# Reordering one half of a cross attention that is interleaved with a shared expert and a router

### What does this kernel compute?

```python
x = x + L0_attn_ref(layernorm(x), ...)          # 16 heads, blocks of 64

def xattn(q_in, k_in, v_in, ...):
    q, k, v = q_in @ Wq + bq, k_in @ Wk + bk, v_in @ Wv + bv
    return softmax(q @ k.T) @ v                  # 77 keys per sequence
x = x + xattn(layernorm(x), ctx, ctx)

def ffn(xt):
    scores = softmax(xt @ gate_w.T)              # 8 experts
    top_vals, top_idx = top_k(scores, 2)
    y = sum over the two chosen e of
        weight_e * ((silu(xt @ W1_e + B1_e) * (xt @ W3_e + B3_e)) @ W2_e + B2_e)
    z = (silu(xt @ sw1 + sb1) * (xt @ sw3 + sb3)) @ sw2 + sb2
    return y + z
x = x + ffn(layernorm(x))
```

### What does the change do?

TensorE's step now runs the scores of half n, then the lower product of the half three before, then the transposes of the probabilities and of half n-1's norm, the first upper product, the transposes of half n+1, the second upper product, the ranks, the gates and last the product with the values. VectorE, ScalarE and SyncE are reordered to match. The ranks move to bank 0, beside the gates, so the next scores wait for the slots. GpSimd's scatters come a half later, all eight of a half between its two roots.

```diff
-RANKS_AT = 0
+RANKS_AT = 320 + HALF * EXPERTS          # in bank 0, no longer bank 3
-DISPATCH_LAG = 3
+DISPATCH_LAG = 4
 # GpSimd, step
                 if not last:
                     norm_scale(n + 1, 2 * n + 1, var2, mv2, var_eps, rs2, rstd2)
-                dispatch(early[:HALF // 2])
-                norm_scale(n, 2 * n + 2 if not last else 2 * n + 1, var3, mv3, var_eps3, rs3, rstd3)
-                dispatch(early[HALF // 2:])
+                dispatch(early)
                 if inner or last:
                     add_shared_bias(n - 1)
+                norm_scale(n, 2 * n + 2 if not last else 2 * n + 1, var3, mv3, var_eps3, rs3, rstd3)
 # SyncE, step
-                if n >= LAG + 2 and n % 2 == 0:
-                    store_base((n - LAG) // 2 - 1)
+                if n >= LAG + 3 and n % 2 == 1:
+                    store_base((n - LAG - 3) // 2)
 # VectorE, step (m = n - LAG)
-                if n >= 3 and n % 2 == 1:
-                    route_ranks(n // 2 - 1)
                 if n >= 1:
                     norm3(n - 1, b - (1 - s), 1 - s)
+                if m >= 1:
+                    shared_y(m - 1)
                 if not last:
                     tile_moments(n + 1, stats, stat2, var2, mv2)
+                if n >= 1:
+                    low_part(n - 1, 1 - n % 2)
...
+                if not last:
+                    norm(n + 1, mv2, rs2, rstd2, xn2, [(turned2, n + 1)], xn2_ready)
                 if m >= 0:
                     shared_h(m)
-                if not last:
-                    norm(n + 1, mv2, rs2, rstd2, xn2, [(turned2, n + 1)], xn2_ready)
+                if n >= 1:
+                    keep_logits(n - 1)
+                if n >= 3 and n % 2 == 1:
+                    route_ranks(n // 2 - 1)
                 dve.wait_ge(cp_ready, n + 1)
...
                 if n >= 1:
-                    keep_logits(n - 1)
                     shared_x_low(n - 1)
                 if n >= 2 and n % 2 == 0:
                     route_logits(n // 2 - 1)
-                if n < HALVES:
-                    low_part(n, n % 2)
-                if m >= 0:
-                    shared_y(m)
 # VectorE, behind the loop
             norm3(HALVES - 1, BATCH - 1, 1)
+            shared_y(HALVES - 3)
+            low_part(EXPERTS - 1, 1)
             shared_h(HALVES - 2)
             keep_logits(HALVES - 1)
+            route_logits(BATCH - 1)
             shared_h_low(HALVES - 2)
             shared_x_low(HALVES - 1)
-            route_logits(BATCH - 1)
             route_ranks(BATCH - 1)
 # ScalarE, step
+                if not first:
+                    copy_xT(n - 1, 1 - s, turned3, 1, xT3, [(sx_lo_made, n - 1)] if n > 1 else [], xT3_copied)
                 if n - LAG >= 0:
                     shared_sil(n - LAG)
-                if not first:
-                    copy_xT(n - 1, 1 - s, turned3, 1, xT3, [(sx_lo_made, n - 1)] if n > 1 else [], xT3_copied)
 # TensorE, step
                 if not first:
-                    pe.wait_ge(lg_kept, n - 1) if not isinstance(n, int) else need(pe, lg_kept, n - 1)
+                    need(pe, lg_kept, n - 1)
+                    need(pe, ids_ready, (n - 2) // 2)
...
-                if n - LAG >= 0:
-                    shared_up(n - LAG, 0)
+                if n - LAG >= 1:
+                    shared_down(n - LAG - 1)
...
                 if not first:
-                    pe.wait_ge(xT2_copied, n + 1)
                     turn(n - 1, xn3[1 - s], 1, xn3_ready, xT3_copied, turned3)
                 if n - LAG >= 0:
+                    shared_up(n - LAG, 0)
+                if not first:
+                    pe.wait_ge(xT3_copied, n)
+                if not last_:
+                    turn(n + 1, xn2, 1, xn2_ready, xT2_copied, turned2)
+                if n - LAG >= 0:
                     shared_up(n - LAG, 1)
+                if n >= 3 and n % 2 == 1:
+                    rank(n // 2 - 1)
+                if not first:
+                    gates(n - 1)
+                if n - LAG >= 0:
                     pe.wait_ge(s_sil, n - LAG + 1)
                 pe.wait_ge(cpT_copied, n + 1)
...
                 last.then_inc(cv_made, 1)
-                if not first:
-                    pe.wait_ge(xT3_copied, n)
-                if not last_:
-                    turn(n + 1, xn2, 1, xn2_ready, xT2_copied, turned2)
-                if not first:
-                    gates(n - 1)
-                if n - LAG >= 0:
-                    shared_down(n - LAG)
-                if n >= 2 and n % 2 == 0:
-                    rank(n // 2 - 1)
 # TensorE, behind the loop
+            shared_down(HALVES - 3)
+            turn(HALVES - 1, xn3[1], 1, xn3_ready, xT3_copied, turned3)
             shared_up(HALVES - 2, 0)
+            shared_up(HALVES - 2, 1)
             pe.wait_ge(lg_kept, HALVES - 1)
-            turn(HALVES - 1, xn3[1], 1, xn3_ready, xT3_copied, turned3)
-            shared_up(HALVES - 2, 1)
+            pe.wait_ge(ids_ready, BATCH - 1)
             gates(HALVES - 1)
             shared_down(HALVES - 2)
             rank(BATCH - 1)
```

More of the change, by code:

```diff
@@ L701, in _ @@
                 load_expert(Block(0, k))
-            for b in range((HALVES - LAG) // 2 - 1, BATCH):
+            for b in range((HALVES - LAG - 4) // 2 + 1, BATCH):
                 store_base(b)
@@ L1039, in route_ranks @@
                 dve.wait_ge(ranked, part + 1)
-                link(nc.vector.tensor_tensor(t8a[:], ps[:, 3, RANKS_AT:RANKS_AT + TILES * EXPERTS].rearrange("p (t e) -> p t e", e=EXPERTS),
+                link(nc.vector.tensor_tensor(t8a[:], ps[:, 0, RANKS_AT:RANKS_AT + TILES * EXPERTS].rearrange("p (t e) -> p t e", e=EXPERTS),
                                              per_tile(next_at[:]), ALU.add))
-                link(nc.vector.tensor_tensor(next_at[:], next_at[:], ps[:, 3, COUNTS_AT:COUNTS_AT + EXPERTS], ALU.add))
+                link(nc.vector.tensor_tensor(next_at[:], next_at[:], ps[:, 0, COUNTS_AT:COUNTS_AT + EXPERTS], ALU.add))
                 for k in range(TOP_K):
@@ L1251, in _ @@
             each_half(act, step)
+            copy_xT(HALVES - 1, 1, turned3, 1, xT3, [(sx_lo_made, HALVES - 1)], xT3_copied)
             shared_sil(HALVES - 2)
-            copy_xT(HALVES - 1, 1, turned3, 1, xT3, [(sx_lo_made, HALVES - 1)], xT3_copied)
             shared_h_high(HALVES - 2)
+            gate_exp(BATCH - 1)
             shared_x_high(HALVES - 1)
-            gate_exp(BATCH - 1)
             split_weights(EXPERTS, 0, EXPERTS // 2 + 1)
@@ L1557, in step @@
                 pe.wait_ge(cp_ready, n + 1)
-                if n >= 3 and n % 2 == 1:
-                    pe.wait_ge(ids_ready, n // 2)
                 for t in range(HALF):
@@ L1617, in rank @@
                 for d in range(TILES):
-                    nc.tensor.matmul(ps[:, 3, RANKS_AT + EXPERTS * d:RANKS_AT + EXPERTS * TILES], (every if d else before)[:],
+                    nc.tensor.matmul(ps[:, 0, RANKS_AT + EXPERTS * d:RANKS_AT + EXPERTS * TILES], (every if d else before)[:],
                                      chosen16[:, 0:TILES - d, :].rearrange("p t e -> p (t e)"), start=(d == 0), stop=(d == TILES - 1), skip_group_check=True)
                 for d in range(TILES):
-                    last = nc.tensor.matmul(ps[:, 3, COUNTS_AT:COUNTS_AT + EXPERTS], every[:], chosen16[:, d, :], start=(d == 0), stop=(d == TILES - 1), skip_group_check=True)
+                    last = nc.tensor.matmul(ps[:, 0, COUNTS_AT:COUNTS_AT + EXPERTS], every[:], chosen16[:, d, :], start=(d == 0), stop=(d == TILES - 1), skip_group_check=True)
                 last.then_inc(ranked, 1)
             each_half(pe, step)
+            shared_down(HALVES - 3)
+            turn(HALVES - 1, xn3[1], 1, xn3_ready, xT3_copied, turned3)
             shared_up(HALVES - 2, 0)
+            shared_up(HALVES - 2, 1)
             pe.wait_ge(lg_kept, HALVES - 1)
-            turn(HALVES - 1, xn3[1], 1, xn3_ready, xT3_copied, turned3)
-            shared_up(HALVES - 2, 1)
+            pe.wait_ge(ids_ready, BATCH - 1)
             gates(HALVES - 1)
```

### What did one profiled run look like?

How to read it: one execution, slowest core, us unless ns; L and a number is a source line. 1 busy time by engine, 2 the same in 40 slices (tenths; PEclk the granted TensorE clock), 3 DMA queues, 4 the chain that set the end, 5 groups by cost and what they waited for, 6 DMA issues and landing times.

```text
span 986.2 us, 28477 instructions
## 1 busy us (share of the span) xinstructions
PE 835.6 (85%) x10852; PEld 561.1 (57%) x10852; DVE 655.1 (66%) x1552; ACT 445.4 (45%) x755; POOL 328.4 (33%) x338
## 2 busy tenths in 40 slices
PE   2989989999999989998997787878786499999991
PEld 1645445555555555555555565656553389888881
DVE  6657677777777777777753467676757267666661
ACT  0322235555555555555564243535352155555551
POOL 5110001111111111111112232656567247667666
PEclk9999999999999999999999586878797699999996
DMA  5599541212213131312000330414246656676652
GB/s 165 170 189 202 146 131 36 72 46 61 56 42 76 31 75 38 76 33 65 4 4 18 110 105 23 130 56 156 72 162 162 175 111 108 103 119 112 105 87 22
DMA packets 96515, 90.07 MB, mean 91 GB/s; under 512 B 13283, under 2 KB 87984, under 8 KB 96256
## 3 DMA queue, kind: packets, MB, share of 16 engines
q1 hardware_dynamic: 79744, 70.89, 27.3%
q0 software_dynamic: 16640, 17.36, 10.2%
HBM read 46.93 MB, written 38.65 MB: 87 GB/s over the span
## 4 chain that ended last, share of the span: by engine, by line
PE 48%; DVE 21%; DMA 11%; issue 11%; POOL 5%; ACT 2%; POOLq 1%; SPq 1%; ACTq 0%; DVEq 0%
DVE mx L787 11%; PE banks L1414 10%; PE banks L1364 5%; PE banks L1340 5%; PE banks L1599 4%; POOL y L551 3%; PE banks L1329 3%; DMA y<-xn,blk_rows 2%; DMA y<-xn,w_raw 2%; PE banks L1365 2%; PE banks L1550 2%; PE banks L1360 2%; PE banks L1387 2%; PE banks L1442 2%; DMA y<-s_h,w_raw 2%
## 5 line engine op out<-in xcount | busy, mean ns | idle before, releaser
L787 DVE TENSOR_REDUCE mx<-banks 128x1 f32<-128x320 f32 (+2 forms) x576 | 279.5, 523 | 105.4 <-PE banks L1365 65.0
L1166 ACT ACTIVATE probs<-banks 128x640 f32<-128x640 f32 (+1 forms) x288 | 207.9, 775 | 177.9 <-PE banks L1395 157.4
L1414 PE MATMUL banks<-probs,v 128*32 128x128 f32 (+2 forms) x3840 | 128.9, 269 | 0.3
L1662 PE MATMUL banks<-xT,w_hi 128*128 128x256 f16 x640 | 112.5, 274 | 2.2 <-issue 2.0
L1414 PEld LDWEIGHTS banks<-probs,v 128*32 128x32 f32 x3840 | 90.0, 109 | 26.8 <-issue 4.5
L439 POOL TENSOR_TENSOR x_rows<-x_rows,att 128x256 f32<-128x256 f32 x32 | 23.1, 722 | 226.6 <-DVE att L830 226.6
L1364 PE MATMUL banks<-k_stack,q_stack 128*64 128x128 f16 x768 | 86.7, 237 | 11.8 <-DVE mx L787 1.9
L1365 PE MATMUL banks<-k_stack,q_stack 128*64 128x192 f16 (+1 forms) x768 | 86.7, 244 | 1.7 <-issue 1.7
L1662 PE MATMUL banks<-xT,w_lo 128*128 128x256 f16 x320 | 87.7, 274 | 0.0
L432 POOL DMA_DIRECT2D q_stack<-mT x64 | 32.0, 505 | 153.0 <-DVE mT L807 152.8
L1364 PEld LDWEIGHTS banks<-k_stack,q_stack 128*64 128x64 f16 x768 | 41.5, 107 | 70.1 <-DVE mx L787 39.3
(11 more groups left out here) (206 smaller groups left out, 1692.6 us busy)
## 6 DMA issues: line engine op xcount, KB each, us to landing
w_raw<-in_w_all SPq DMA_DIRECT2D x9, 768.0 KB, 6.2
blk_rows<-slots SPq DMA_DIRECT2D x20, 265.0 KB, 3.2
w_raw<-slots SPq DMA_DIRECT2D x20, 265.0 KB, 3.3
k_stack<-qk_parts SPq DMA_DIRECT2D x72, 64.0 KB, 2.2
q_stack<-qk_parts SPq DMA_DIRECT2D x72, 64.0 KB, 2.3
v_rows<-v_out SPq DMA_DIRECT2D x16, 272.0 KB, 4.6
v<-v_rows SPq DMA_DIRECT2D x8, 544.0 KB, 4.5
v<-v_rows SPq DMA_DIRECT2D x16, 272.0 KB, 5.9
```

Source lines behind the costliest of these rows:

```text
L787: nc.vector.tensor_reduce(mx[:, pair, col:col + 1], WORK[r][:, 0:width], AX.X, ALU.max).then_inc(work_used[r], 1)
L1166: nc.scalar.activation(probs[q % 3][:, 2 * p:2 * p + 2, 0:width], ST[p][:, :, 0:width], ACT.Exp, scale=SCALE).then_inc(exped[p], 1)
L1414: last = nc.tensor.matmul(PO[32 * k:32 * k + 32, bank, at:at + tokens.stop - tokens.start], V[hf][:, which, key_tile, h * VW:h * VW + 32], ...
L1662: last = nc.tensor.matmul(ps[:, base + r, GROUP * m:GROUP * m + GROUP], w[:, e, which, c, P * m:P * m + P], (x_lo if lo else x_hi)[r][:, c ...
```

### How fast was the old version?

| what | value |
|---|---|
| median of 3 runs | 986.52 us |
| profiled execution, its own time | 987.9 us |
| its span | 986.2 us |
| TensorE busy | 835.6 us (85%) |
| VectorE busy | 655.1 us (66%) |
| ScalarE busy | 445.4 us (45%) |
| GpSimd busy | 328.4 us (33%) |

### What did the forecast say?

No engine was taken as full in the last four halves; VectorE's waits, 7.1 us a half, were to shrink. 986.5 less 10 in the loop plus 4 in the tail gave about 980 us, range 967 to 993.

### Faster or slower?

Run time went up by 2.7%.

The changed kernel takes 1012.64 us (median of 4 runs) where the kernel before took 985.12 us (4 runs): a ratio of 1.0272, 95% interval 1.0241 to 1.0302. It is slower by 27.5 us, outside the predicted range. The profiled execution has a span of 1011.6 us against 986.2.

The account below looks back on a forecast made before the run.

Parts of the forecast that it names:

- wait for the second upper product: VectorE in the later halves: the wait stays, behind the next half's transposes, estimated at 3.5 to 4 us a half.
- no longer wait for the scores: VectorE's row maximum in each half: the 2.7 us wait there should go, as the scores run during the router.
- the cast ahead of `sh_lo`: VectorE, last four halves: cast done early since `sh_lo` follows the attention's update; the wait was 5.9 us in all.
- the root that GpSimd works out behind eight scatters: GpSimd's root in each half, behind eight scatters: 1 us more of waiting for VectorE.
- VectorE's waits together: Last four halves: about 5 us of waiting a half in place of 7.1, some 2 us less.
- the gain from the third half on: Cross attention loop: some 2 us less a half, 10 us over the five halves from the third on.
- Eight more of these scatters: GpSimd in the tail: 32 scatters in place of 24, 8 x 1.28 = 10 us more; net 4 to 5 us.
- an earlier start: Tail: last bias ends about 23 us behind the last row maximum, from 28.6, with no second scatter group ahead.
- The half ahead of the tail: Last half before the tail: claimed shorter, helping the last bias end about 23 us behind the last row maximum.
- The way named to the other side: Loop and tail: GpSimd's late second root eats each half's saving, longer scatter queue paid in full, 997 us; slower by over 1%: 0.16.

### Why was the prediction wrong?

**The main cause.** The loop runs over eight halves of 512 tokens, 0 to 7. The change puts the transposes of half n+1 on TensorE between the two upper products of the shared expert, and TensorE works in order. The transposes need VectorE's norm of half n+1, which needs a root (an inverse square root for the norm) from GpSimd; behind them stand the second upper product, the gates and the product with the values, all of which VectorE waits for. So a piece that served the next half came to hold up this one. With those transposes alone moved back behind the product with the values, the kernel took 989.68 us in place of 1012.64: 23 of the lost 27.5 us. VectorE's wait for the second upper product fell from 22.3 to 1.3 us in the last four halves ahead of the last row maximum, halves 3 to 6.

**The waits that were to go did go, one of them by luck.** The forecast had the row maximum (VectorE's first step on a half's scores) no longer wait for the scores, and the cast ahead of `sh_lo` done in time: 10.8 and 5.9 us of waiting in halves 3 to 6 became none. The first held with the transposes moved back too. The second owed it to the late update of x, behind which `sh_lo` comes: with the transposes moved back and the update early again, `sh_lo` waited 4.7 us for the cast.

**The wait for the second upper product was mis-sized.** This is the step that failed. The wait was seen, and put at 3.5 to 4 us a half, with 1 us more for the root that GpSimd works out behind eight scatters. It measured 3.9 to 6.6 us, 5.6 on average, and VectorE's waits together 8.7 us a half where 5 had been forecast. Two things were left out of the sum. The norm of half n+1 waits 1.24 us in each half for the other root, the one ahead of the scatters; the root behind them cost 0.86 us, in every second half only. And TensorE, having stood for 3.9 us in half 6, ran on at the lower of its two clock levels: the granted clock was 0.50, the 1.2 GHz level, over the transposes and 0.61 on average over the second upper product (1.94 and 4.14 us, against 1.09 and 2.59 at a granted 1.00 with the gap filled by extra matmuls). Filling the gaps from half 2 on moved the kernel's time by only 2.4 us, to 1010.29, with overlapping intervals, so there the clock adds to the loss and does not make it.

**The sum left out where the update of x stands, and that operations can lengthen.** The update of x by the attention's result, behind which `sh_lo`, the moments, `sx_lo` and the router come, started 9.4 us behind the row maximum before, by these rows of its timeline in half 6:

```profile
683.83 0.48 DVE L943 TENSOR_REDUCE neg_max<-banks 128x4 f32<-128x308 f32 x1 [1.36 <-PE banks L1550]
...
693.22 1.66 DVE L964 SCALAR_TENSOR_TENSOR x_rows<-banks,row_rec,x_rows 128x256 f32<-128x256 f32 x4
```

In the changed kernel it started 20.1 us behind, and 12.7 with the transposes moved back. Part of that delay is made up for by work that now runs ahead of the update: half 6 took 30.7 us for 27.3. Halves 3 to 6 took 28.0 us each where they had taken 25.3 and about 23 had been forecast. Of the 10.9 us that they lost together, 4.6 are more waiting (34.8 us for 30.2) and 3.6 longer busy time of VectorE (74.5 us for 70.9), most of it in two operations that met GpSimd's bias, its addition of the shared expert's bias to `x` (3.40 us for 1.38 and 2.55 for 1.22); the other 2.7 us are short gaps that no wait is named for.

**The early halves were not looked at.** The forecast took the gain from the third half on and left the first ones alone. Half 1 went from 15.4 to 25.0 us: it has no shared expert yet, and there the product with the values, which had followed the transposes of half 0's norm at once, now stands behind the transposes of half 2 and the gates. TensorE stood 6.21 us for those transposes and then had a granted clock of 0.50: the gates took 3.42 us for 1.85 and the product with the values 3.76 for 2.03. With the transposes moved back the half took 19.0 us. With GpSimd's part of the change alone put into the kernel before it took 18.0, with the norm of half 2 at 3.40 us beside the bias.

**The tail was mis-sized.** In the tail behind the loop GpSimd scatters the rows that are left. Eight more of these scatters were forecast at 10 us, less 5 to 6 for an earlier start: 4 to 5 net. The stretch from the last row maximum to the last scatter's start grew by 8.7 us. The scatters cost 12.2 us more, 44.4 us for 32.2: most came 1.28 us apart, as forecast, but single ones took 1.2 to 2.4 us where others took 1.0, in the kernel before too, and the queue stood once for the slots (1.17 us). The start came only 3.5 us earlier: the bias ahead of it ended 25.1 us behind the last row maximum where 23 had been forecast. The half ahead of the tail did not get shorter, as the forecast had it: its update of x started 14.3 us behind the last row maximum, for 10.3 before, with or without the transposes moved back. In that half there are no transposes of a next half; both upper products now stand behind the transposes of the probabilities, where the first had stood ahead of them, and TensorE stood 6.78 us for the probabilities. That this order makes the 4 us is a reading of the rows; it was not tried by itself. With GpSimd's part alone put into the kernel before, the scatters began 21.7 us behind the last row maximum and the tail grew by 3.6 us.

**The way named to the other side was not the one that came.** It had the loop's gain lost to GpSimd's late second root, for 997 us. The waits for both roots came to 6.7 us over four halves, and to the same 6.7 us with the transposes moved back, at 989.68 us; GpSimd's part alone gave 993.26 us, which is near 997, but without any wait for a root in those halves. The loss had another source, one that the forecast had named and counted as small.

**What is left of the loss without those transposes.** The kernel with them moved back is 4 us over the kernel before. By its trace the tail is 8.7 us longer than before and the loop 1.5 us shorter. That loop loses 10.3 us over four halves where operations of VectorE meet GpSimd's bias. That the kernel would come ahead of the kernel before without these two losses is an estimate; it was not tried. GpSimd's part of the change (the scatters a half later, all eight and the bias ahead of the second root) cost 7.7 us alone in the kernel before, so by the difference of two runs, an estimate, the rest of the reordering gave 3 to 4 us back.

### What carries over to other kernels?

In an engine that works in order, a piece for the next stage belongs behind the pieces that end this one, unless its input is surely there; so ask of each piece that is moved forward what it waits for and what then stands behind it. The later place has a price too (here the next scores waited 4.7 us over four halves for the copy of the transposes), and it was the smaller one. Count the time from the stage's start to the step that most work hangs on (here the update of x), before and after, beside the sum of waits. Follow the first and the last turns of a loop by themselves, since pieces that fill a gap in the steady state are missing there.

### What did the runs show of the hardware?

An operation of VectorE with two tiles of SBUF as inputs (SBUF is the memory on the chip from which GpSimd reads too), and the norm, is held up while GpSimd adds the bias. Two views of the changed kernel, VectorE's timeline and GpSimd's:

```profile
594.80 3.40 DVE L899 TENSOR_SCALAR xn<-x_rows,mv,rs 128x256 f32<-128x256 f32 x4 [1.24 <-POOL rs L457]
```

```profile
594.74 2.35 POOL L501 TENSOR_TENSOR x_rows<-x_rows,b_all 128x1024 f32<-128x1024 f32 x1
```

The same norm takes 1.38 us where no bias runs, 2.0 us less; with the transposes moved back `sx_lo` took 3.98 us for 1.19, 2.8 us more. What the held operations have in common is their end: in all ten meetings of `sh_lo` or `sx_lo` with a bias in these runs the operation ended 1.1 us behind the bias, close to its own length, wherever it had begun. The norm above ends 1.1 us behind the bias too, the first of its four operations 0.14 us behind. An operation that reads one of its tiles from a bank of TensorE's results was not lengthened. With GpSimd's part alone in the kernel before, `s_h` took its usual 1.41 us inside a bias:

```profile
614.98 1.41 DVE L916 SCALAR_TENSOR_TENSOR s_h<-banks,b_sb,s_h 128x512 f32<-128x512 f32 x2 [2.52 <-PE banks L1598]
```

```profile
614.27 2.36 POOL L501 TENSOR_TENSOR x_rows<-x_rows,b_all 128x1024 f32<-128x1024 f32 x1
```

Moving the bias behind the second root did not take the meeting away but brought it to another norm (3.40 us for 1.38), and the time stayed at 1012.71 us.

The Trainium skill, page "SBUF — State Buffer", section "SBUF: two separate sides", says that VectorE and GpSimd share a pair of ports under an exclusive lock: an operation of GpSimd, or one of VectorE in a two-port mode or with two inputs from SBUF, holds it for its whole instruction if it starts first, and the other is blocked. The rows agree that such an operation is held up as a whole: `sx_lo` and `sh_lo` read two tiles of SBUF, and `s_h`, which was not held up, only one. They differ in who goes first, by the starts on record: with the transposes moved back an `sx_lo` started 0.39 us ahead of the bias (702.60 and 702.99 us) and was lengthened all the same, to 3.83 us, while the bias took its 2.35 us. Which mode the norm ran in, no row here shows.
